# First attention: the row maximum from a first set of scores, a second set turned, with the maximum as three more contraction rows

**Profiler page.** The page is one execution under the profiler, slowest core; times in us unless marked ns, Lnnn a source line. Parts: engine busy times, 40 slices in busy tenths (PEclk is TensorE's granted clock), DMA queues, the critical chain, the costliest instruction groups (busy, mean ns, idle before and its releaser), DMA issues. The chain is left out here.

```text
span 4223.8 us, 98618 instructions
## 1 busy us (share of the span) xinstructions
PE 3696.7 (88%) x29218; PEld 2455.8 (58%) x29218; DVE 3511.9 (83%) x9546; ACT 2112.2 (50%) x4487; POOL 1236.1 (29%) x1017
## 2 busy tenths in 40 slices
PE   4888888888887888888599999999999997888888
PEld 2555555555554666666366666666666664666666
DVE  7888888888886998998488788888878886999997
ACT  3556656665663222222366666666666663222222
POOL 3333333333331444444211111111111111444443
PEclk8999999999998999999799999999999998999999
DMA  3453353353450111111533332333333220111111
GB/s 96 82 105 81 78 104 78 80 105 75 81 104 21 37 37 37 37 37 37 143 65 70 73 68 57 62 57 68 73 70 66 57 56 22 38 37 37 37 37 35
DMA packets 268210, 268.62 MB, mean 64 GB/s; under 512 B 23760, under 2 KB 257104, under 8 KB 267856
## 3 DMA queue, kind: packets, MB, share of 16 engines
q1 hardware_dynamic: 257616, 247.62, 27.7%
q10 hardware_dynamic: 10240, 16.79, 1.6%
HBM read 163.65 MB, written 83.89 MB: 59 GB/s over the span
## 5 line engine op out<-in xcount | busy, mean ns | idle before, releaser
L597 DVE CUSTOM_DVE_ANT_0 b_biased<-b_s_ps,b_table 128x512 f32<-128x512 f32 x1024 | 692.1, 684 | 195.7 <-PE b_s_ps L851 185.4
L745 ACT ACTIVATE b_probs<-b_t_ps 128x512 f32<-128x512 f32 x1024 | 610.4, 596 | 426.0 <-PE b_t_ps L861 426.0
L861 PE MATMUL b_t_ps<-b_flip,b_shifted 128*128 128x128 f32 x4096 | 634.9, 278 | 0.7 <-DVE b_shifted L608 0.4
L861 PEld LDWEIGHTS b_t_ps<-b_flip,b_shifted 128*128 128x128 f32 x4096 | 527.0, 144 | 117.8 <-DVE b_shifted L608 13.9
L597 DVE CUSTOM_DVE_ANT_0 a_biased<-a_s_ps,a_table 128x128 f32<-128x128 f32 (+3 forms) x1024 | 487.3, 485 | 106.7 <-PE a_s_ps L851 46.5
L745 ACT ACTIVATE a_probs<-a_t_ps 128x128 f32<-128x128 f32 (+3 forms) x1024 | 441.7, 436 | 259.0 <-PE a_t_ps L861 237.9
L861 PE MATMUL a_t_ps<-ident,a_shifted 128*128 128x128 f32 x2560 | 470.9, 283 | 101.1 <-DVE a_shifted L608 95.5
L851 PE MATMUL b_s_ps<-b_k_stack,b_q_stack 96*128 96x512 bf16 x1024 | 404.2, 396 | 76.8 <-issue 52.2
L608 DVE TENSOR_SCALAR b_shifted<-b_biased,b_top 128x512 f32<-128x512 f32 x768 | 429.1, 559 | 3.0 <-PE b_t_ps L861 3.0
L861 PEld LDWEIGHTS a_t_ps<-ident,a_shifted 128*128 128x128 f32 x2560 | 297.4, 142 | 224.1 <-DVE a_shifted L608 121.1
L1349 PE MATMUL f_down<-wd_t,f_h_t 128*128 128x256 f32 x1536 | 421.6, 433 | 5.0 <-DVE f_x_out L1224 3.4
(11 more groups left out here) (161 smaller groups left out, 6222.6 us busy)
## 6 DMA issues: line engine op xcount, KB each, us to landing
qk_parts<-a_parts SPq DMA_DIRECT2D x64, 384.0 KB, 2.7
a_q_stack<-qk_parts SPq DMA_DIRECT2D x192, 128.0 KB, 4.6
a_k_stack<-qk_parts SPq DMA_DIRECT2D x192, 128.0 KB, 4.4
qk_parts<-b_parts SPq DMA_DIRECT2D x64, 384.0 KB, 2.5
b_q_stack<-qk_parts SPq DMA_DIRECT2D x192, 128.0 KB, 4.3
b_k_stack<-qk_parts SPq DMA_DIRECT2D x192, 128.0 KB, 4.6
a_swapped<-a_plain ACTq DMA_DIRECT2D x128, 128.0 KB, 2.1
a_x_in<-in_x SPq DMA_DIRECT2D x16, 512.0 KB, 5.1
```

Source lines behind the costliest of these rows:

```text
L597: dve.tensor_tensor_reduce(out=biased[:, n % RING, 0:keys], in0=s_ps[n % RING][:, 0:keys], in1=table[:, 0 if rotary else head, first:first ...
L745: act.activation(probs[:, u % 2, m % G, 0:keys // P, :], t_ps[m % 2][:, 0:keys].rearrange("p (k q) -> p k q", q=P), ACT.Exp, scale=-1.0 if ...
L861: ins = pe.transpose(t_ps[m % 2][:, k * P:(k + 1) * P], shifted[:, m % RING, k * P:(k + 1) * P], (ident if rotary else flip)[:, :])
```

**Old kernel.**

| what | us |
|---|---|
| device time, median (lowest, highest) | 4,226.48 (4,225.91, 4,232.17) |
| span of the profiled execution, first to last instruction | 4,223.8 |
| TensorE busy in the span | 3,696.7 (88%) |
| VectorE busy | 3,511.9 (83%) |
| ScalarE busy | 2,112.2 (50%) |
| GpSimd busy | 1,236.1 (29%) |
| first attention: VectorE, biased copy with maximum (L597), 1,024 | 487.3 |
| first attention: VectorE, subtraction of the maximum (L608), 704 | 402.8 |
| first attention: ScalarE, exp (L745), 1,024 | 441.7 |
| first attention: TensorE, transposes (L861), 2,560 | 470.9 |
| first attention: TensorE, scores (L851), 1,024 | 314.3 |
| first attention: TensorE, probabilities times values (L878), 5,120 | 260.4 |

**Task.**

```python
x = x + attn_a(layernorm(x))     # 16 heads of 16, rotary, causal; x is 16 x 512 x 256, float32
x = x + ffn(layernorm(x))        # 256 -> 704 -> 256, weights and activations in blockwise fp4
x = x + attn_b(layernorm(x))     # 16 heads of 16, a position bias, no mask
x = x + ffn(layernorm(x))

def attn_a(x):                   # 16 batches, 512 positions
    xn = layernorm(x) * gamma + beta
    q, k, v = heads(xn @ Wq + bq), heads(xn @ Wk + bk), heads(xn @ Wv + bv)
    q, k = rope(q), rope(k)
    scores = q @ k.T / 4
    scores = scores * mask + (1 - mask) * -1e9        # mask: lower triangle
    return x + softmax(scores) @ v @ Wo + bo
```

**Modification.** The function `attention` is rewritten and called for the first attention; the old one stays, renamed `attention_by_turning`, and is called for the second, so that there nothing changes. In the new one a step is four heads and one tile of 128 keys, all steps of all 16 batches are written out without a loop, and three things run at different leads. Twelve steps ahead the scores are computed query-major, the causal mask is added by a second small product with a bf16 identity, and VectorE takes row maxima from PSUM, up to four heads in one reduction. Per half batch the maxima are turned, split into three bf16 parts and moved through HBM into three more rows of the query stack (99 rows in place of 96), against rows of -1 in the key stack. In its own step the scores are computed a second time, key-major, with these rows, the mask added in the same way; ScalarE takes exp straight from PSUM for two heads at a time. Probabilities times values then goes by key tiles into four column strips with up to 512 queries. The splits into bf16 parts move from ScalarE to GpSimd, the DMA starts of the rotation's pair swap from ScalarE to SyncE, and there are three stacks in place of two. The preparation begins 36 steps ahead of the first weighted step. The diff, cut to its core:

```diff
+TROWS = KROWS + 3
+STACKS = 3
+RES = 4
+PERIOD = (H // G) * NT
+CHUNKS = B * PERIOD
+LEAD = 12
+FIRST_STEP = -36
+LAST_STEP = CHUNKS + PERIOD
...
+        s_ps = [ps(f"s_ps{i}", [P, L]) for i in range(2)]
+        t_ps = [ps(f"t_ps{i}", [P, 2, L]) for i in range(2)]
+        o_ps, misc = ps("o_ps", [P, L]), ps("misc", [P, L])
...
+        def packed(qt):
+            return (4, 2, 1, 1)[qt] if rotary else 1
+        def unit_of(step, i):
+            per = [G // packed(qt) for qt in range(NT)]
+            return step // NT * sum(per) + sum(per[:step % NT]) + i // packed(step % NT)
+        def ends_unit(step, i):
+            return (i + 1) % packed(step % NT) == 0
...
+            def move_tops(n):
+                sp.wait_ge(top_split, n + 1)
+                since(sp, top_loaded[n % 2], 16 * (n // 2))
+                sp.dma_start(tops[n % 2], top_t[:, :, :]).then_inc(top_saved[n % 2], 16)
+                since(sp, turned, 16 * (n - STACKS + 1))
+                sp.wait_ge(top_saved[n % 2], 16 * (n // 2 + 1))
+                sp.dma_start(q_stack[n % STACKS][KROWS:TROWS, :, :].rearrange("a h (t n) -> a (h t) n", n=P),
+                             tops[n % 2].rearrange("r a n -> a r n")).then_inc(top_loaded[n % 2], 16)
...
+            def split(p, i):
+                n, j = 4 * p + i, i % 2
+                if rotary:
+                    rotate(p, i)
+                else:
+                    pool.wait_ge(misc_read, upto("item", p, i))
+                whole = qk[0 if rotary else j][:, :]
+                since(pool, parts_saved[j], 16 * (2 * p + i // 2))
+                pool.tensor_copy(parts[:, j, 0, :], whole).then_inc(hi_done, 1)
+                pool.wait_ge(hi_done, n + 1)
+                since(pool, lo_done, n)
+                pool.tensor_tensor(rest[:, :], whole, parts[:, j, 0, :], ALU.subtract).then_inc(rest_done, 1)
+                pool.wait_ge(rest_done, n + 1)
+                pool.tensor_copy(parts[:, j, 1, :], rest[:, :]).then_inc(mid_done, 1)
+                pool.wait_ge(mid_done, n + 1)
+                pool.tensor_tensor(parts[:, j, 2, :], rest[:, :], parts[:, j, 1, :], ALU.subtract)\
+                    .then_inc(lo_done, 1)
...
+            def row_max(s, i):
+                (n, gi, qt), u = chunk(s), unit_of(s, i)
+                heads, keys = packed(qt), keys_of(qt)
+                h = G * gi + i + 1 - heads
+                row = top[:, n % 2, 0:HT * NT].rearrange("p (h t) -> p h t", t=NT)
+                dve.wait_ge(scored, u + 1)
+                if s % 8 == 0 and i == heads - 1:
+                    since(dve, misc_filled, upto("top", (n - 2) // 2, n % 2))
+                if rotary:
+                    dve.tensor_reduce(out=row[:, h:h + heads, qt],
+                                      in_=s_ps[u % 2][:, 0:heads * keys].rearrange("p (h k) -> p h k", h=heads),
+                                      op=ALU.max, axis=AX.X).then_inc(maxed, 1)
...
+            def split_tops(n):
+                rows = HT * NT
+                dve.wait_ge(misc_filled, upto("top", n // 2, n % 2))
+                if n:
+                    dve.wait_ge(top_saved[(n - 1) % 2], 16 * ((n - 1) // 2 + 1))
+                dve.tensor_copy(top_t[:, 0, :], misc[0:rows, 0:P]).then_inc(top_hi, 1)
+                dve.wait_ge(top_hi, n + 1)
+                dve.tensor_tensor(top_rest[:, :], misc[0:rows, 0:P], top_t[:, 0, :], ALU.subtract).then_inc(misc_read, 1)
+                dve.wait_ge(misc_read, upto("top", n // 2, n % 2))
+                dve.tensor_copy(top_t[:, 1, :], top_rest[:, :]).then_inc(top_mid, 1)
+                dve.wait_ge(top_mid, n + 1)
+                dve.tensor_tensor(top_t[:, 2, :], top_rest[:, :], top_t[:, 1, :], ALU.subtract).then_inc(top_split, 1)
...
+            def exps(s, pr):
+                q0 = first_q(chunk(s)[2])
+                act.wait_ge(turned, 2 * s + pr + 1)
+                since(act, weighed, s - 1)
+                act.activation(probs[:, s % 2, 2 * pr:2 * pr + 2, q0:L], t_ps[pr][:, :, q0:L], ACT.Exp,
+                               scale=SCALE if rotary else 1.0).then_inc(probs_ready, 1)
...
+            def turn_top(n):
+                pe.wait_ge(maxed, unit_of(8 * (n + 1), 0))
+                pe.transpose(misc[:, 0:P], top[:, n % 2, :], ident[:, :]).then_inc(misc_filled, 1)
...
+            def score(s, i):
+                (n, gi, qt), u = chunk(s), unit_of(s, i)
+                h, keys = G * gi + i, keys_of(qt)
+                place = i % packed(qt)
+                if s % 8 == 0 and i == 0:
+                    pe.wait_ge(stack_loaded[n % STACKS], LOADS * (n // STACKS + 1))
+                if place == 0:
+                    since(pe, maxed, u - 1)
+                ins = pe.matmul(s_ps[u % 2][:, place * keys:(place + 1) * keys],
+                                q_stack[n % STACKS][0:KROWS, h, qt * P:(qt + 1) * P],
+                                k_stack[n % STACKS][0:KROWS, h, 0:keys],
+                                start=(place == 0), stop=not rotary, skip_group_check=True)
+                if rotary:
+                    ins = pe.matmul(s_ps[u % 2][:, (place + 1) * keys - P:(place + 1) * keys], ident_b[:, :], mask[:, :],
+                                    start=False, stop=True, skip_group_check=True)
+                if ends_unit(s, i):
+                    ins.then_inc(scored, 1)
...
+            def turn(s, pr):
+                n, gi, kt = chunk(s)
+                q0 = first_q(kt)
+                if s % 8 == 0 and pr == 0:
+                    pe.wait_ge(stack_loaded[n % STACKS], LOADS * (n // STACKS + 1))
+                    pe.wait_ge(top_loaded[n % 2], 16 * (n // 2 + 1))
+                since(pe, probs_ready, 2 * s + pr - 1)
+                if not rotary:
+                    pe.wait_ge(seeded, 2 * s + pr + 1)
+                for i in range(2):
+                    h = G * gi + 2 * pr + i
+                    if not rotary and i >= ACT_SEEDS[pr]:
+                        for t in range(NT):
+                            pe.matmul(t_ps[pr][:, i, t * P:(t + 1) * P],
+                                      table[:, n % 2 * HT + h, P * (kt + t):P * (kt + t + 1)], ident[:, :],
+                                      is_transpose=True, start=(t == 0), stop=False, skip_group_check=True)
+                    ins = pe.matmul(t_ps[pr][:, i, q0:L], k_stack[n % STACKS][0:TROWS, h, kt * P:(kt + 1) * P],
+                                    q_stack[n % STACKS][0:TROWS, h, q0:L], start=rotary, stop=not rotary,
+                                    skip_group_check=True)
+                    if rotary:
+                        ins = pe.matmul(t_ps[pr][:, i, q0:q0 + P], ident_b[:, :], mask_t[:, :],
+                                        start=False, stop=True, skip_group_check=True)
+                ins.then_inc(turned, 1)
...
+            def weigh(s):
+                n, gi, kt = chunk(s)
+                b, g, q0 = s // PERIOD, s % PERIOD // NT, first_q(kt)
+                pe.wait_ge(probs_ready, 2 * s + 2)
+                if s % PERIOD == 0:
+                    pe.wait_ge(misc_read, upto("v", b, 1))
+                if kt == 0:
+                    since(pe, o_copied, s // NT)
+                for j in range(G):
+                    ins = pe.matmul(o_ps[VW * j:VW * (j + 1), q0:L], values[:, b % 2, kt, G * g + j, :],
+                                    probs[:, s % 2, j, q0:L], start=(kt == 0), stop=(kt == NT - 1),
+                                    tile_position=(0, VW * j), skip_group_check=True)
+                ins.then_inc(weighed, 1)
...
+            for step in range(FIRST_STEP, LAST_STEP):
+                b, r = divmod(step, PERIOD)
+                for i in range(G):
+                    if scoring(step):
+                        score(step + LEAD, i)
+                    if i == 0 and 0 <= step < CHUNKS:
+                        turn(step, 0)
+                    if i == 1:
+                        if 0 <= step - 1 < CHUNKS:
+                            weigh(step - 1)
+                        fill_misc(step, 0)
+                    if i == 2 and 0 <= step < CHUNKS:
+                        turn(step, 1)
+                    if i == 3:
+                        fill_misc(step, 1)
...
+def attention_by_turning(nc, name, rotary, x_src, x_dst, scratch, ident, w, vecs, tables, ffn_weights=None):
...
+        attention_by_turning(nc, "b", False, x2, x3, scratch, ident,
```

More of the change, by code:

```diff
@@ L79 @@
 UNTIE = 1.0 - 2.0 ** -23
+TROWS = KROWS + 3
[6 more added lines that the diff above has]
+LAST_STEP = CHUNKS + PERIOD
+SET_UP = {True: STACKS + 11, False: STACKS + 7}
+ACT_SEEDS = (2, 1)
+MISC_USES = ((0, 0, "item", 1, 2), (1, 0, "o", -1, 3), (1, 1, "item", 1, 3), (2, 0, "heads", -1, 0),
+             (3, 0, "v", 1, 0), (4, 0, "top", 0, 1), (4, 1, "v", 1, 1), (5, 0, "o", 0, 0), (5, 1, "z", 2, 0),
+             (6, 0, "z", 2, 1), (7, 0, "item", 2, 0), (8, 0, "item", 2, 1), (9, 0, "o", 0, 1),
```

(11 more changed lines are left out.)

536 lines of the change are left out of this document (535 added, 1 removed).

**After the run.** The edit hardly moved the run time (+0.29%).

| what | before | after |
|---|---|---|
| device time, median of 16 runs, us | 4,229.5 | 4,241.99 |
| profiled execution: span, us | 4,223.8 | 4,239.4 (its device time 4,241.47) |
| TensorE busy in the span, us | 3,696.7 | 3,602.7 |
| VectorE busy | 3,511.9 | 3,149.5 |
| ScalarE busy | 2,112.2 | 1,802.1 |

The ratio after to before is 1.0029, 95% interval 1.0022 to 1.0037: the kernel is slower by 0.3%, although VectorE lost 362 us of work and ScalarE 310.

The account below looks back on a forecast made before the run. TensorE was to set the batch: some 62 to 65 us of work, 70 with waits. Fifteen batches at 8.4 us less give 126 us back, the longer start costs about 20: 4,120 us, 4,040 to 4,195 at 8 in 10.

Parts of the forecast that it names:

- VectorE falls from 68 to about 46 us a batch: First attention: VectorE's work per batch drops from 68 to about 46 us as biased copies and shifts go, row maxima come.
- 68 less 30 and 25, plus 28: VectorE per batch, in us: biased copies (about 30) and shifts (25) go, row maxima (about 28) come in.
- TensorE keeps 62 to 65 us a batch, and the second scores and the masks cost what they add: First attention: TensorE keeps some 62 to 65 us of work a batch; second scores and masks add about 10 each.
- 22 off and 20 on: TensorE per batch: 160 dropped transposes save about 22 us; second scores and 128 mask products add about 10 each.
- With waits on two score banks, a batch takes 70 us: First attention: TensorE sets the batch, at 70 us with waits on two score banks, against 78.4 us before.
- 5 to 8 us: Waiting on two score banks, between TensorE's some 62 to 65 us of work and the 70 us batch.
- The longer start costs about 20 us: Start of the first attention: 36 steps of preparation, 12 of them with scores, cost about 20 us.
- The way to end slower: Small products cost more, two-bank scores stall TensorE behind VectorE: batch 80 us, kernel 4,275 us; slower given 0.09.

**Why the prediction was wrong, and how little was missing.**

The main cause: VectorE, which works through its list in order, waited for a late transfer in front of row maxima that TensorE needed. The transfer is the DMA that swaps the pairs for the rotation: it landed in 2.1 us (median) before the change and in 5.5 after it. VectorE waited 6 us a batch for it before the product with the sine, the row maxima behind that product came late, TensorE with its two score banks (the two buffers that the scores go to) stood for up to 6.4 us at a time, and after one such stand of 5.24 us ran the next 5 us at a granted clock of 0.53. With two of the four sine products moved one and two steps later in VectorE's order, and nothing else, the kernel took 4,126.5 us in place of 4,242.0, and a batch 69.4 us in place of 77.4.

Why the swap lands late is less firmly known. It is not that SyncE starts it: with its start alone put back on ScalarE, the median was 6.7 us and the kernel took 4,215.0. The late ones are started just behind twelve stack loads of 128 KB, 8.2 us in one case from SyncE's queue and 6.9 from ScalarE's; before the change the loads went six at a time, and a swap behind six landed in 3.2. That is read from the traces; no run moved the loads alone.

- *VectorE falls from 68 to about 46 us a batch.* Right: 397.97 us busy in 700, 44 us a batch; a row maximum over 512 columns took 685 ns, the biased copy 686. The terms that the step names (68 less 30 and 25, plus 28) add up to 41, though, so that the number is better than its working.
- *TensorE keeps 62 to 65 us a batch, and the second scores and the masks cost what they add.* The figure came out, 63 us, but in part by luck: 176 us busy in 200 are 69 a batch, and the terms named, 22 off and 20 on, make 67. The masks, put at about 10 us a batch, were worth about 5: leaving out all 128 of them took 43 us of TensorE's busy time out of 700, at a clock of 0.90 in place of 0.94, and only 11 us out of the kernel, which took 4,230.8 us.
- *With waits on two score banks, a batch takes 70 us.* This step failed: 77.4. It allowed 5 to 8 us for TensorE and VectorE waiting for each other and looked only at the work of the engines. Who else VectorE waits for, and whether it does so ahead of a row maximum, was not asked; that the swap's start had moved stood in the description of the change, but not which transfers it would land behind. With that wait out of the way the kernel gives 69.4 us a batch: 60.4 of TensorE's work and 9.0 of standing, so the 5 to 8 us are near what the two engines' waits cost without the late swap, though no row stood behind them.
- *The longer start costs about 20 us.* Too small: the first weighting comes 76 us later, 42 us more than before come back at the end, and 34 remain. Most of the 76 lies between the first score and the first weighting, 73 us (72.1 to 145.0) in place of 8 (61.3 to 68.9): the scores run twelve of a batch's 16 steps ahead, which at 77.4 us a batch is an estimated 58 us. The fill of the rows of -1 on GpSimd (10.4 us) puts VectorE's first statistics at 17.65 us in place of 4.80; with the fill on VectorE and its waits behind the first norms the kernel took 4,229.5 us, 12 less, but the first weighting came no earlier (145.8), so that the traces do not show where the 12 us come from.
- *The way to end slower: costly small products, and the two-bank scores stalling TensorE behind VectorE, a batch at 80 us.* Half of it happened. The stall was real, the small products were not its reason, and what VectorE was doing while TensorE stood was waiting for a DMA.

What remains between a batch of 69.4 us and TensorE's work of some 60 is partly the length of the reductions: with the sine products late and the maxima cut to 32 columns a head, the kernel took 4,080.6 us and a batch 67.5. The rest of the gap was not taken apart, and a third score bank was not tried.

**What to carry to other kernels.**

When an engine loses a third of its work and the time stays, look at the instruction ahead of the one that others wait for: an in-order engine hands on every wait in its list, and two buffers hold only until both are full. A transfer that comes to stand behind other loads has a new landing time, whichever engine starts it (6.7 and 5.5 us here); its consumer belongs as late in its engine's order as what hangs on it allows. A sum of work over engines gives the time only after each of them has been asked what it waits for.

**What the runs showed of the hardware.**

- A wait of 5.24 us on TensorE cost more than itself: in the 5 us behind it the granted clock was 0.53, and it was back at 1.00 in the 5 us after that; eight products took 3.54 us there and 2.00 later. The Trainium skill, "TensorE: Matmul & The Clock Gate", section "Part 1: The HAM clock gate", tells of two clock levels, 1.2 and 2.4 GHz, with the lower one granted after idleness; the trace agrees. Less work can lower the clock too: without the mask products TensorE was busy 524 us of 700 in place of 567, and its clock fell from 0.94 to 0.90.
- The same swap, two transfers of 128 KB, landed in 2.0 us ahead of twelve stack loads of that size and in 8.2 behind them. Started from ScalarE's queue its median was 6.7 us, no better than SyncE's 5.5.
- Filling 3 partitions by 4,096 bf16 took 3.51 us on GpSimd, and filling 128 partitions by 4,096 float32 took 3.52: that few partitions take part does not make it short. On VectorE each such fill of 3 partitions shows as 3.47 us, but the next one starts 4.28 us behind it, and three of them held the engine for 12.05 us.
